# A core's attention and expert kernel: the table of near values stored as 112 and 15 rows behind the fills, and the list steps of three quarters spread over seven heads

## The chip, the cores and the metric

One core of a Trainium2 chip runs the whole kernel. The metric is device time in microseconds of one execution; the figure for a kernel is the median of its runs.

## The reference

The input is 4 sequences of 1024 tokens with 128 channels. A normalised copy goes through attention with 16 heads of 8 channels, whose scores and values have tables by clipped distance, and through a layer of 64 experts beside a shared one; both results are added to the input.

```python
qkv = (x @ w_qkv.T).reshape(B, N, 3, H, hd).transpose(2, 0, 3, 1, 4)
attn = jnp.einsum('bhid,bhjd->bhij', q, k)
attn = attn + jnp.take_along_axis(qL, idx, axis=-1)                    # idx: distance clipped to -31 .. 31
attn = attn + jnp.swapaxes(jnp.take_along_axis(kL, idx, axis=-1), 2, 3)
attn = jax.nn.softmax(attn, axis=-1)
out = jnp.einsum('bhij,bhjd->bhid', attn, v)
out = out + jnp.einsum('inbh,hnd->bhid', S, rpe_v_table)               # S: attention summed by distance
...
_, idx = jax.lax.top_k(scores + gate_b, K)                             # K = 6 of E = 64 experts
pos = jnp.arange(T * K) - starts[se]                                   # place of a token in its expert's list
xb = jnp.zeros((E, CAP, D), xf.dtype).at[se, pos].set(xf[tok], mode='drop')   # CAP = 64 tokens each
```

## The kernel before

The kernel is written engine by engine: each of SP (which only issues transfers), GpSimd, TensorE, ScalarE and VectorE has its own program, and semaphores order them. An engine executes its program in order, so an instruction that waits holds everything behind it on that engine.

**Prologue.** The 4096 tokens go through in 8 groups of 512 (function `group` of each engine). A group projects queries and keys, cuts each into three bf16 parts (ScalarE L1229 to L1244, VectorE L1433 to L1436 and L1415, GpSimd L629 to L636) and SP stores the parts to the DRAM images `q_img` and `k_img` (function `stores`, 16 transfers a group: L400, L455, L456). Groups use two buffers in turn, so ScalarE's first activation of group g, L1229, waits until the stores of group g - 2 have landed (`stacks_out`).

Ahead of these stores SP issues, in this order: the loads (to L418); six stores of the split distance tables, once VectorE has cut them (`tabs_cut`, L395); three stores that build `toe_d`, the table of near values by distance, once VectorE has them (`tv_ready`, L427, L428, L430); the fills, which write zeros into `dq_d` and `aj_d` (L433, L434, L438) and ones into rows of the images (L445, 8 transfers). The third store of `toe_d` takes `Ym`, 127 rows (one for each distance) of 16 pieces of 8 float32. Nothing reads what the fills and table stores have written before the heads begin.

**Heads.** 64 pairs of sequence and head (called heads, h) run one after another as a pipeline over 16 slots s: TensorE computes 128 by 512 scores twice, once to find each row's maximum, which VectorE takes from PSUM (`tops`, L1615, two PSUM banks in turn, for head h + 1), and once for the exponentials of ScalarE (L1277). At s = 0 VectorE joins the maxima (`top`, L1603), which TensorE transposes (L981) at s = 1. At s = 7 VectorE subtracts a part of the bias table (`dq_s`, L1665) once ScalarE has copied it (`ajp`, L1322). At s = 13 it masks `Ym` (L1652) once TensorE has made the near values. After 30 heads the experts run, then the other heads.

**Routing in between.** VectorE also routes the tokens to experts, by quarters q of the tokens, 7 heads for each: `routing(h)` gives (q, j) with h + 3 = 7q + j. At j = 0, 1, 2 `route` does softmax, top 6 and the keys at slots 5, 8, 10, 12, 15; at j = 2, s = 13 TensorE transposes the keys and ScalarE copies them into `KT` (`keys_out`, waits for `list_of` of the quarter before). Then the quarter's list of the 64 best keys is made by eight rounds of `max` (L1537) and `match_replace` (L1539) over 576 columns. These are 16 steps in each of the four quarters, at j = 3 to 6 and the slots in `LISTING`: even ones a `max`, odd ones a `match_replace`, the last a copy of the list into `KT` (L1541; a signal, `halves_ready`, in the last quarter). A step waits for its own end. Quarters 0 to 3 make their lists in heads 0 to 3, 7 to 10, 14 to 17 and 21 to 24. In head 25 the lists are merged, ScalarE first joining the halves at s = 0 (`halves_together`).

In VectorE's program of a slot the order is: `tops`, the work of that slot's own kind, `route` with the list step, then at s = 7 `dq_s`.

Of the kernel before, what the change touches and what calls it, by code (L numbers as in the profile page):

```python
# [34 lines left out]
K_PART = [0, 0, 1, 1, 0, 2]  # L35
Q_PART = [0, 1, 0, 1, 2, 0]
# [3 lines left out]
REACH = SPAN + P - 1  # L40
VARS = 2
DIST = 4 * TILE - 1
# [7 lines left out]
DROW = 1024 + 128  # L50
SLOTS = 16
LAG = 6
LISTING = (3, 5, 6, 7)
PAIR = 2
CHUNKS = 4
PITCH = 1024 + TILE
# [30 lines left out]
def program(nc, x, wqkvg, w_proj, b_proj, rk_far, rq_far, rk_dist, rq_dist, rv_rows, rv_far,  # L87
            gate_b, w13, w2, ws1, ws3, ws2, ident_c, tri_c, kconst_c, vmask_c, slot_c, out):
    B, N, C = x.shape
# [3 lines left out]
    H = 16  # L93
    HD = C // H
# [7 lines left out]
    CAP = 64  # L102
# [4 lines left out]
    with ctx:  # L107
# [82 lines left out]
        at = 0  # L190
# [180 lines left out]
        def rows(t, offset, pattern):  # L371
            return bass.AP(t.tensor, offset, pattern)
# [14 lines left out]
        def _(sp):  # L387
# [21 lines left out]
            for dst, src in ((wq_s, wqkvg), (ws1_s, ws1), (ws3_s, ws3), (wp[:, :], w_proj),  # L409
# [7 lines left out]
            sp.dma_start(vm_s, vmask_c[:, 0:2 * P]).then_inc(w_in, 16)  # L417
            sp.dma_start(rvf_s, rv_far).then_inc(w_in, 16)  # L418

            sp.wait_ge(tabs_cut, 1)  # L420
            parts_out(tab_stack[:, :, 0, :], tprt[:, :, 0, :], K_PART, tabs_out)
            parts_out(tab_stack[:, :, 1, :], tprt[:, :, 1, :], Q_PART, tabs_out)

            sp.wait_ge(zero_set, 1)
            sp.wait_ge(tv_ready, 1)
            edge = (REACH - DIST) // 2
            sp.dma_start(toe_d[:, 0:edge, :].rearrange("h m d -> h (m d)"), Z[0:H, 0:edge * HD]).then_inc(toe_out, 16)  # L427
            sp.dma_start(rows(toe_d, (edge + DIST) * HD, [[8 * HD, edge // 8], [REACH * HD, H], [1, 8 * HD]]),  # L428
                         dq_e[0:edge // 8, :].rearrange("p (h x) -> p h x", h=H)).then_inc(toe_out, 16)
            sp.dma_start(toe_d[:, edge:edge + DIST, :].rearrange("h m d -> m h d"),  # L430
                         Ym[0:DIST, 0:C].rearrange("p (h d) -> p h d", h=H)).then_inc(toe_out, 16)
            for k in range(2):
                sp.dma_start(dq_d[k, :, 0:64], Z[:, 0:64]).then_inc(zeros_out, 16)  # L433
                sp.dma_start(dq_d[k, :, 64 + N:DROW], Z[:, 0:DROW - 64 - N]).then_inc(zeros_out, 16)  # L434
# [6 lines left out]
            for half in range(2):  # L441
                tok = slice(half * (T // 2), (half + 1) * (T // 2))
                ones = Q2[0:H, :, :].rearrange("p a n -> p (a n)").unsqueeze(1).broadcast_to([H, 3, 2 * N])
                for img, row in ((q_img, 48), (q_img, 57), (k_img, 51), (k_img, 54)):
                    sp.dma_start(img[:, row:row + 3, tok], ones).then_inc(ones_out, 16)  # L445

            def stores(g, p, k2):
                tok = bass.ds(g * 512, 512)
# [12 lines left out]
            for p in range(2):  # L461
                sp.wait_ge(stacks_out[p], STORES * (G // 2))
            sp.wait_ge(tabs_out, 96)
            sp.wait_ge(toe_out, 48)
            sp.wait_ge(ones_out, 16 * 8)
            sp.wait_ge(psum_zeroed, 1)

# [898 lines left out]
        def _(dve):  # L1366
            n = [0]

            def step(ins):

                n[0] += 1
                ins.then_inc(dve_step, 1)
                dve.wait_ge(dve_step, n[0])
# [128 lines left out]
            def route(q, j, s):  # L1502

                b8 = slice(QB * q, QB * q + QB)
                blocks = range(QB * q, QB * q + QB)
                if (j, s) == (0, 5):
                    step(dve.tensor_reduce(rmax[:, b8], LG[:, b8, :], AX.X, ALU.max))
                if (j, s) == (0, 10):
                    dve.tensor_tensor(RB, LG[:, b8, :], over_e(rmax[:, b8]), ALU.subtract).then_inc(route_max, 1)
                if (j, s) == (0, 15):  # L1510
                    dve.wait_ge(route_exp, q + 1)
                    step(dve.tensor_reduce(rsum[:, b8], RB, AX.X, ALU.add))
                    step(dve.reciprocal(rsum[:, b8], rsum[:, b8]))
                if (j, s) == (1, 5):
                    dve.tensor_tensor(LG[:, b8, :], RB, over_e(rsum[:, b8]), ALU.mult).then_inc(scores_ready, 1)
                if (j, s) == (1, 10):
                    dve.wait_ge(scores_ready, q + 1)
                    dve.memset(RV66[:, :, E:E + 2], BIG)
                    step(dve.tensor_tensor(RV66[:, :, 0:E], LG[:, b8, :], gb_s[:, :].unsqueeze(1).broadcast_to([P, QB, E]), ALU.add))
                if j == 1 and s in (12, 15):  # L1520
                    for blk in blocks[0:QB // 2] if s == 12 else blocks[QB // 2:QB]:
                        ins = dve.max(top8[:, blk, :], RV66[:, blk - QB * q, :])
                    step(ins)
                if j == 2 and s in (5, 8):
                    for blk in blocks[0:QB // 2] if s == 5 else blocks[QB // 2:QB]:
                        ins = dve.match_replace(RV66[:, blk - QB * q, :], top8[:, blk, :], RV66[:, blk - QB * q, :], -BIG)
                    step(ins)
                if (j, s) == (2, 10):
                    dve.scalar_tensor_tensor(out=RB, in0=RV66[:, :, 0:E], scalar=-BIG, in1=over_e(tcol[:, b8]),
                                             op0=ALU.is_equal, op1=ALU.mult).then_inc(key_ready, 1)  # L1530
                if s in LISTING and 3 <= j:
                    r, replace = divmod(4 * (j - 3) + LISTING.index(s), 2)
                    first = lists[:, 8 * r:8 * r + 8]
                    if r == 0 and not replace:
                        dve.wait_ge(key_read, q + 1)
                    if not replace:
                        step(dve.max(first, KT[:, :]))  # L1537
                    elif r < 7:
                        step(dve.match_replace(KT[:, :], first, KT[:, :], -1.0))  # L1539
                    elif q < 3:  # L1540
                        dve.tensor_copy(KT[:, 0:CAP], lists[:, :]).then_inc(list_of, 1)  # L1541
                    else:
                        dve.sem_inc(halves_ready, 1)

            def merge(r):

# [46 lines left out]
            def iteration(i, c, peeled):  # L1593
                h = 4 * i + c
                on = lambda m: (not peeled) or 0 <= c + m < HEADS
                for s in range(SLOTS):
# [60 lines left out]
                    q_r, j_r = routing(h)  # L1657
                    if q_r is not None:
                        route(q_r, j_r, s)
                    if s == 7 and on(3):  # L1660
                        for part in range(2):
                            dve.wait_ge(aj_high, 2 * h + 7 + part)
                            src = PS[:, 6 + part, :].rearrange("p (a n) -> p a n", n=P)[:, :, 0:DIST]
                            dst = dq_s[:, 512 * part:512 * part + 512].rearrange("p (a n) -> p a n", n=P)[:, :, 0:DIST]
                            dve.tensor_tensor(dst, src, ajp[:, 0, 4 * part:4 * part + 4, 0:DIST],  # L1665
                                              ALU.subtract).then_inc(aj_copied, 1)
# [122 lines left out]
```

## Time and profile before

| | us |
|---|---|
| median of 3 runs | 1510.13 |
| their range | 1498.06 to 1512.44 |
| the profiled execution | 1493.73 |
| its span, first to last instruction | 1491.9 |

| engine | busy us | share of the span |
|---|---|---|
| TensorE (matmul) | 1304.4 | 87% |
| TensorE (weight load) | 865.7 | 58% |
| VectorE | 1155.7 | 77% |
| ScalarE | 802.8 | 54% |
| GpSimd | 538.6 | 36% |

In the profile PE is TensorE, PEld its weight load, DVE VectorE, ACT ScalarE, POOL GpSimd, SPq the queue of transfers that SP issues. PEclk is the clock granted to TensorE as a share of the full one. A letter L with a number is a line of the kernel. Where a wait ended is inferred from semaphores; "issue" is time in which the engine waited for nothing that the profile shows. A share is an average over stages with different limits, so the rows below are taken by stage.

### The profile page before, as it was taken

The numbers are of one execution on the slowest core, as the hardware profiler recorded it, in microseconds if no ns is written. First come the engines' busy times: TensorE is split into PE (matmuls) and PEld (weight loads), VectorE is DVE, ScalarE is ACT, GpSimd is POOL, SyncE is SP. The second block draws the span as 40 slices with busy tenths as digits, with TensorE's granted clock in tenths as the row PEclk, the third lists the DMA queues.
The fourth block names the chain that finished last, engine by engine and source line by source line (L and its number), as shares of the span: only waits on it lengthen the run. The fifth ranks groups of instructions, "written<-read, shape, count | busy, mean of one in ns | idle before, by whom it ended". The sixth has DMA issues, their size and how long they took to land.

```text
span 1491.9 us, 67619 instructions
## 1 busy us (share of the span) xinstructions
PE 1304.4 (87%) x29626; PEld 865.7 (58%) x29626; DVE 1155.7 (77%) x2468; ACT 802.8 (54%) x1408; POOL 538.6 (36%) x555
## 2 busy tenths in 40 slices
PE   2548459899999999999899899999999999999997
PEld 1324226566666656656566766666666666666665
DVE  7448358788799888989887558888888888888882
ACT  1224215565466556656556236666666666666654
POOL 2325312222222222222234514444445544444533
PEclk9869656999899999999999759999999999999999
DMA  4575476677677767768677648988988988888762
GB/s 99 101 174 151 136 199 199 183 227 214 181 211 208 209 180 197 223 181 212 181 199 210 197 127 216 240 217 210 234 222 235 232 230 225 217 226 222 191 166 80
DMA packets 261511, 289.53 MB, mean 194 GB/s; under 512 B 42409, under 2 KB 193058, under 8 KB 261392
## 3 DMA queue, kind: packets, MB, share of 16 engines
q1 hardware_dynamic: 147520, 230.91, 54.4%
q10 hardware_dynamic: 102400, 50.35, 14.9%
q0 software_dynamic: 11472, 6.83, 3.5%
q8 instruction: 57, 0.93, 0.3%
q14 instruction: 62, 0.51, 0.1%
HBM read 173.84 MB, written 116.43 MB: 195 GB/s over the span
## 4 chain that ended last, share of the span: by engine, by line
PE 51%; DVE 25%; DMA 7%; issue 7%; SPq 5%; ACT 3%; POOL 1%; DVEq 1%; ACTq 0%; POOLq 0%
PE PS L727 46%; DVE tops L1615 12%; DVE dq_s L1665 5%; DMA WT<-aj_d 4%; PE PS L1086 2%; ACT ajp L1322 2%; SPq L433 2%; DVE lists L1537 1%; SPq L400 1%; DVE KT L1539 1%; PE PS L1074 1%; DMA dq_s<-dq_d 1%; DVEq L1620 1%; DVE mx L1610 1%; SPq L445 1%
## 5 line engine op out<-in xcount | busy, mean ns | idle before, releaser
L1277 ACT ACTIVATE PT<-PS 128x512 f32<-128x512 f32 x1024 | 593.1, 597 | 429.0 <-PE PS L727 412.8
L1615 DVE TRANSPOSE_TENSOR_REDUCE tops<-PS 128x16 f32<-128x512 f32 x1024 | 687.7, 701 | 89.7 <-PE PS L727 76.2
L727 PE MATMUL PS<-Q,K 65*32 65x512 bf16 (+29 forms) x11904 | 647.1, 324 | 59.3 <-DVE tops L1615 41.7
L727 PEld LDWEIGHTS PS<-Q,K 65*32 65x32 bf16 (+1 forms) x11904 | 292.3, 98 | 268.7 <-DVE tops L1615 110.9
L668 POOL COPY WP<-PT 128x768 f32<-128x768 f32 x128 | 105.5, 824 | 676.9 <-PE PS L727 662.8
L727 PE MATMUL PS<-PT,Vst 128*9 128x256 f32 (+7 forms) x7552 | 326.4, 288 | 0.6 <-ACT PT L1277 0.3
L727 PE MATMUL PS<-WT,eye 96*32 96x96 bf16 (+2 forms) x4352 | 280.0, 207 | 9.8 <-DMA WT<-aj_d 7.6
L727 PEld LDWEIGHTS PS<-PT,Vst 128*9 128x9 f32 x7552 | 167.9, 92 | 60.8 <-issue 13.0
L727 PEld LDWEIGHTS PS<-WT,eye 96*32 96x32 bf16 x4352 | 171.3, 100 | 38.1 <-DMA WT<-aj_d 10.6
L687 POOL TENSOR_TENSOR ajp<-dq_s,ajp 128x508 bf16<-128x508 f32 x128 | 147.9, 1155 | 10.4
L1665 DVE TENSOR_TENSOR dq_s<-PS,ajp 128x508 f32<-128x508 f32 x128 | 82.9, 685 | 71.8 <-ACT ajp L1322 71.4
L656 POOL DMA_INDIRECT acc_d<-XNA,tok_i x64 | 100.9, 1576 | 57.2 <-DMA acc_d<-XNA,tok_i 50.2
L727 PEld LDWEIGHTS PS<-WP,TOE 128*64 128x64 f32 x3072 | 102.5, 147 | 16.8 <-issue 16.8
L727 PE MATMUL PS<-WP,TOE 128*64 128x64 f32 (+1 forms) x3072 | 111.1, 233 | 1.0 <-issue 1.0
L685 POOL CAST ajp<-dq_s 128x508 bf16<-128x508 f32 x128 | 81.7, 638 | 65.0 <-DVE dq_s L1665 65.0
L1086 PE MATMUL PS<-ident,dq_s 127*128 127x127 f32 x512 | 85.3, 292 | 15.2 <-DMA dq_s<-dq_d 15.2
L1322 ACT ACTIVATE ajp<-PS 128x508 bf16<-128x508 f32 x128 | 76.4, 597 | 37.5 <-PE PS L727 37.0
L727 PE MATMUL PS<-PT,WT 128*88 128x512 f32 (+2 forms) x128 | 57.1, 641 | 44.8 <-ACT TOE L1234 29.5
L1317 ACT ACTIVATE dq_e<-PS 128x1024 f32<-128x1024 f32 x64 | 65.5, 1024 | 30.4 <-PE PS L727 30.4
L1086 PEld LDWEIGHTS PS<-ident,dq_s 127*128 127x128 f32 x512 | 57.1, 148 | 32.3 <-issue 32.3
L1652 DVE TENSOR_TENSOR Ym<-PS,ymask 128x512 f32<-128x512 f32 x64 | 44.2, 691 | 31.5 <-PE PS L727 30.7
L727 PEld LDWEIGHTS PS<-PT,WT 128*88 128x88 f32 (+2 forms) x128 | 16.8, 161 | 71.9 <-issue 34.9
(205 smaller groups left out, 1049.5 us busy)
## 6 DMA issues: line engine op xcount, KB each, us to landing
aj_d<-ajp SPq DMA_DIRECT2D x256, 192.0 KB
WT<-aj_d ACTq DMA_DIRECT2D x256, 192.0 KB, 5.3
dq_d<-dq_e SPq DMA_DIRECT2D x64, 512.0 KB, 5.1
dq_s<-dq_d SPq DMA_DIRECT2D x64, 512.0 KB
TOE<-toe_d SPq DMA_DIRECT2D x33, 768.0 KB, 6.0
Q<-q_img SPq DMA_DIRECT2D x128, 120.0 KB
K<-k_img SPq DMA_DIRECT2D x128, 120.0 KB
q_img<-PT SPq DMA_DIRECT2D x48, 128.0 KB, 2.4
```

Source lines behind the costliest of these rows:

```text
L656: pool.indirect_dma_start(out=acc_d, out_offset=bass.IndirectOffsetOnAxis(ap=tok_i[:, 1 + half, n:n + 1], axis=0), in_=Y[:, n, :], in_offs ...
L668: pool.tensor_copy(WP[:, 4 * part:4 * part + 4, :], src).then_inc(win_in[part], 1)
L685: pool.tensor_copy(low[:, 0], r1).then_inc(aj_mid, 1)
L687: pool.tensor_tensor(low[:, 1], r1, low[:, 0], ALU.subtract).then_inc(aj_parts, 1)
L727: return pe.matmul(o, l, r, start=start, stop=stop, skip_group_check=True)
L1086: pe.matmul(PS[:, bank, a * P:a * P + DIST], dq_s[0:DIST, J * P:(J + 1) * P], ident[0:DIST, 0:DIST], start=a == 0, stop=False, is_transpos ...
L1277: act.activation(PT[:, TILE + N * J + 512 * half:TILE + N * J + 512 * half + 512], PS[:, 2 + u % 2, :], ACT.Exp).then_inc(s2_read, 1)
L1317: act.activation(dq_e[:, :], MISC, ACT.Copy).then_inc(dq_copied, 1)
L1322: act.activation(ajp[:, 0, 4 * part:4 * part + 4, 0:DIST], PS[:, 6 + part, :].rearrange("p (a n) -> p a n", n=P)[:, :, 0:DIST], ACT.Copy). ...
L1615: dve.tensor_reduce(tops[:, (h + 1) % 2, s // 2, 16 * (s % 2):16 * (s % 2) + 16], PS[:, s % 2, :].rearrange("p (c i) -> p c i", i=TILE), A ...
L1652: dve.tensor_tensor(Ym[:, :].rearrange("p (m x) -> p m x", x=8), PS[:, 6, :].rearrange("p (m x) -> p m x", x=8), ymask[:, :].unsqueeze(1). ...
L1665: dve.tensor_tensor(dst, src, ajp[:, 0, 4 * part:4 * part + 4, 0:DIST], ALU.subtract).then_inc(aj_copied, 1)
```

## The change

There are two parts. In SP's prologue the fills move ahead of the table stores, and the store of the 127 rows of `Ym` becomes two transfers, of 112 and of 15 rows; the semaphore `toe_out` then counts to 64. In VectorE's heads the list steps leave `route` for a function of their own, called right behind it, and their slots change. For quarters 0 to 2 twelve steps stand at slots 5, 7, 12 of the heads j = 3 to 6, two more (the last but one round's `max` and `match_replace`) at slots 7 and 12 of the next head, the last `max` at slot 7 of the one after, and the copy at slot 12 of the third; these three heads are j = 0, 1, 2 of the next quarter. The last quarter keeps four steps a head, at slots 5, 7, 12, 15.

```diff
-LISTING = (3, 5, 6, 7)
+LAST_LIST = [(j, s) for j in range(3, 7) for s in (5, 7, 12, 15)]
+LIST = [(j, s) for j in range(3, 7) for s in (5, 7, 12)] + [(7, 7), (7, 12), (8, 7), (9, 12)]
...
+        def list_step(h, s):
+            q, j = divmod(h + 3, 7)
+            if q == 3 and (j, s) in LAST_LIST:
+                return q, LAST_LIST.index((j, s))
+            if 0 <= q < 3 and (j, s) in LIST:
+                return q, LIST.index((j, s))
+            if 0 <= q - 1 < 3 and (j + 7, s) in LIST:
+                return q - 1, LIST.index((j + 7, s))
+            return None, None
...
-            sp.wait_ge(tabs_cut, 1)
-            parts_out(tab_stack[:, :, 0, :], tprt[:, :, 0, :], K_PART, tabs_out)
-            parts_out(tab_stack[:, :, 1, :], tprt[:, :, 1, :], Q_PART, tabs_out)
             sp.wait_ge(zero_set, 1)
-            sp.wait_ge(tv_ready, 1)
-            edge = (REACH - DIST) // 2
...
-            sp.dma_start(toe_d[:, edge:edge + DIST, :].rearrange("h m d -> m h d"),
-                         Ym[0:DIST, 0:C].rearrange("p (h d) -> p h d", h=H)).then_inc(toe_out, 16)
             for k in range(2):
                 sp.dma_start(dq_d[k, :, 0:64], Z[:, 0:64]).then_inc(zeros_out, 16)
...
+            sp.wait_ge(tabs_cut, 1)
+            parts_out(tab_stack[:, :, 0, :], tprt[:, :, 0, :], K_PART, tabs_out)
+            parts_out(tab_stack[:, :, 1, :], tprt[:, :, 1, :], Q_PART, tabs_out)
+
+            sp.wait_ge(tv_ready, 1)
+            edge = (REACH - DIST) // 2
...
+            for a, b in ((0, 112), (112, DIST)):
+                sp.dma_start(toe_d[:, edge + a:edge + b, :].rearrange("h m d -> m h d"),
+                             Ym[a:b, 0:C].rearrange("p (h d) -> p h d", h=H)).then_inc(toe_out, 16)
...
-                if s in LISTING and 3 <= j:
-                    r, replace = divmod(4 * (j - 3) + LISTING.index(s), 2)
...
+            def list_of_quarter(q, at):
+                r, replace = divmod(at, 2)
+                first = lists[:, 8 * r:8 * r + 8]
+                if r == 0 and not replace:
+                    dve.wait_ge(key_read, q + 1)
+                if not replace:
+                    step(dve.max(first, KT[:, :]))
+                elif r < 7:
+                    step(dve.match_replace(KT[:, :], first, KT[:, :], -1.0))
+                elif q < 3:
+                    dve.tensor_copy(KT[:, 0:CAP], lists[:, :]).then_inc(list_of, 1)
+                else:
+                    dve.sem_inc(halves_ready, 1)
...
                     if q_r is not None:
                         route(q_r, j_r, s)
+                    q_l, at = list_step(h, s)
+                    if q_l is not None:
+                        list_of_quarter(q_l, at)
...
-                    dve.wait_ge(toe_out, 48)
+                    dve.wait_ge(toe_out, 64)
```

## Rows read from the trace of the kernel before

**Rows 1.** SP's queue, timeline: start us, duration us, engine, line, operation, count

```profile
15.05 0.27 SPq L418 DMA_DIRECT2D ew<-in_rv_far  x1
...
23.54 3.19 SPq L395 DMA_DIRECT2D tab_stack<-ew  x6
...
31.18 0.27 SPq L430 DMA_DIRECT2D toe_d<-Ym  x1
...
31.49 22.29 SPq L433 DMA_DIRECT2D dq_d<-PT  x1
...
74.41 6.87 SPq L400 DMA_DIRECT2D q_img<-PT  x6
...
87.26 3.76 SPq L400 DMA_DIRECT2D q_img<-PT  x6
```

**Rows 2.** ScalarE, timeline, L1229 of groups 1, 2, 6, 7; brackets: idle before

```profile
43.44 0.60 ACT L1229 ACTIVATE PT<-PS 128x512 f32<-128x512 f32 x1 [1.28 <-PE PS L727]
...
88.71 0.60 ACT L1229 ACTIVATE PT<-PS 128x512 f32<-128x512 f32 x1 [35.15 <-issue]
...
136.92 0.60 ACT L1229 ACTIVATE PT<-PS 128x512 f32<-128x512 f32 x1 [1.28 <-PE PS L727]
...
148.31 0.60 ACT L1229 ACTIVATE PT<-PS 128x512 f32<-128x512 f32 x1 [1.28 <-PE PS L727]
```

**Rows 3.** DMA view of the stretch 31.5 to 53 us

```profile
DMA packets 2106, 0.12 MB, mean 6 GB/s; under 512 B 2103, under 2 KB 2103, under 8 KB 2106
```

**Rows 4.** windows, heads 7-33: length; PE, PEld, DVE, ACT, POOL busy; PEclk, DMA share, GB/s

```profile
362.89:384.87 21.98, 20.27 (x455) 13.37 (x449) 17.62 (x36) 11.57 (x20) 5.12 (x6) 0.84 0.73 208
...
406.91:425.88 18.97, 17.25 (x459) 11.40 (x453) 17.42 (x35) 11.54 (x20) 5.13 (x6) 1.00 0.75 194
...
425.88:444.10 18.22, 17.25 (x459) 11.40 (x453) 16.71 (x34) 11.52 (x20) 5.12 (x6) 1.00 0.69 193
...
462.48:480.38 17.90, 17.14 (x449) 11.51 (x449) 16.72 (x41) 11.44 (x21) 5.48 (x7) 1.00 0.70 201
...
933.15:950.42 17.27, 16.96 (x459) 11.43 (x453) 14.68 (x29) 11.44 (x20) 8.21 (x8) 1.00 0.98 247
```

**Rows 5.** waits of PE in head 7 (362.89 to 384.87 us)

```profile
PE PS L727 <- DVE tops L1615: 1.6, 2, 1.4
```

**Rows 6.** windows, one us in head 7, columns as in rows 4

```profile
378.00:379.00 1.00, 1.00 (x24) 0.55 (x13) 0.73 (x2) 0.60 (x1) 0.00 (x0) 0.50 0.76 175
```

**Rows 7.** DMA view of 10 to 100 us, issues: KB each, us to landing

```profile
tab_stack<-ew SPq DMA_DIRECT2D x6, 64.0 KB, 1.7
```

**Rows 8.** GpSimd, timeline, last cut of group 0

```profile
44.69 1.03 POOL L636 TENSOR_TENSOR TOE<-WP,zcol 64x512 bf16<-64x512 f32 x1
```

**Rows 9.** lines L1537 and L1539: duration ns min/median/max, first and last start

```profile
L1537 DVE MAX8 lists<-KT x32: 717/740/762, 224.0 to 704.4; 128x8 f32<-128x576 f32 x32
...
L1539 DVE MATCH_REPLACE8 KT<-lists,KT x28: 735/738/740, 226.4 to 703.0; 128x576 f32<-128x576 f32 x28
```

**Rows 10.** VectorE, timeline, head 33 from s = 6 to the subtraction

```profile
939.32 1.31 DVE L1615 TRANSPOSE_TENSOR_REDUCE tops<-PS 128x16 f32<-128x512 f32 x2 [0.23 <-PE PS L727]
941.51 1.29 DVE L1665 TENSOR_TENSOR dq_s<-PS,ajp 128x508 f32<-128x508 f32 x2 [0.88 <-ACT ajp L1322]
```

**Rows 11.** VectorE, timeline, the subtraction of head 7

```profile
372.96 1.28 DVE L1665 TENSOR_TENSOR dq_s<-PS,ajp 128x508 f32<-128x508 f32 x2
```

**Rows 12.** VectorE, timeline, the subtraction of head 10

```profile
435.21 1.27 DVE L1665 TENSOR_TENSOR dq_s<-PS,ajp 128x508 f32<-128x508 f32 x2
```

**Rows 13.** VectorE, timeline, head 12, the work at s = 12 and 15

```profile
475.99 0.57 DVE L1522 MAX8 yg<-ew 128x8 f32<-128x66 f32 x4
...
479.71 0.57 DVE L1522 MAX8 yg<-ew 128x8 f32<-128x66 f32 x4
```

**Rows 14.** waits of PE in head 12 (462.48 to 480.38 us)

```profile
PE PS L981 <- DVE top L1603: 0.6, 1, 0.6
PE PS L727 <- DVE tops L1615: 0.2, 1, 0.2
```

More of the change, by code:

```diff
@@ L418, in _ @@
             sp.dma_start(rvf_s, rv_far).then_inc(w_in, 16)
-            sp.wait_ge(tabs_cut, 1)
-            parts_out(tab_stack[:, :, 0, :], tprt[:, :, 0, :], K_PART, tabs_out)
-            parts_out(tab_stack[:, :, 1, :], tprt[:, :, 1, :], Q_PART, tabs_out)
             sp.wait_ge(zero_set, 1)
-            sp.wait_ge(tv_ready, 1)
-            edge = (REACH - DIST) // 2
-            sp.dma_start(toe_d[:, 0:edge, :].rearrange("h m d -> h (m d)"), Z[0:H, 0:edge * HD]).then_inc(toe_out, 16)
-            sp.dma_start(rows(toe_d, (edge + DIST) * HD, [[8 * HD, edge // 8], [REACH * HD, H], [1, 8 * HD]]),
-                         dq_e[0:edge // 8, :].rearrange("p (h x) -> p h x", h=H)).then_inc(toe_out, 16)
-            sp.dma_start(toe_d[:, edge:edge + DIST, :].rearrange("h m d -> m h d"),
-                         Ym[0:DIST, 0:C].rearrange("p (h d) -> p h d", h=H)).then_inc(toe_out, 16)
             for k in range(2):
@@ L445, in _ @@
                     sp.dma_start(img[:, row:row + 3, tok], ones).then_inc(ones_out, 16)
+            sp.wait_ge(tabs_cut, 1)
[3 more added lines that the diff above has]
+            edge = (REACH - DIST) // 2
+            sp.dma_start(toe_d[:, 0:edge, :].rearrange("h m d -> h (m d)"), Z[0:H, 0:edge * HD]).then_inc(toe_out, 16)
+            sp.dma_start(rows(toe_d, (edge + DIST) * HD, [[8 * HD, edge // 8], [REACH * HD, H], [1, 8 * HD]]),
+                         dq_e[0:edge // 8, :].rearrange("p (h x) -> p h x", h=H)).then_inc(toe_out, 16)
+            for a, b in ((0, 112), (112, DIST)):
+                sp.dma_start(toe_d[:, edge + a:edge + b, :].rearrange("h m d -> m h d"),
+                             Ym[a:b, 0:C].rearrange("p (h d) -> p h d", h=H)).then_inc(toe_out, 16)
             def stores(g, p, k2):
@@ L463, in _ @@
             sp.wait_ge(tabs_out, 96)
-            sp.wait_ge(toe_out, 48)
+            sp.wait_ge(toe_out, 64)
             sp.wait_ge(ones_out, 16 * 8)
@@ L1530, in route @@
                                              op0=ALU.is_equal, op1=ALU.mult).then_inc(key_ready, 1)
-                if s in LISTING and 3 <= j:
-                    r, replace = divmod(4 * (j - 3) + LISTING.index(s), 2)
[L1533 to L1543, printed above, removed]
+            def list_of_quarter(q, at):
[11 more added lines that the diff above has]
+                    dve.sem_inc(halves_ready, 1)
             def merge(r):
```

## The prediction

> **What bounds the kernel now.** I read three things in this order: the prologue (the projections, 20 to 165 us) by the timelines of SP's queue and of ScalarE, then the time per head by windows from one L1603 to the next, then the waits inside single heads.
>
> In the prologue a group of 512 tokens takes 11.39 us (136.92 to 148.31), but group 2 starts 88.71 - 43.44 = 45.27 us after group 1, with ScalarE idle for 35.15 us [rows 2]. ScalarE there waits for `stacks_out[0]`, the stores of group 0, which SP starts only at 74.41 [rows 1]. SP is late because of one instruction: the fill that follows `toe_d<-Ym` takes 22.29 us to issue [rows 1]. In that stretch 2106 packets pass, nearly all under 512 B, at 6 GB/s [rows 3]. `toe_d<-Ym` is 127 rows of 16 pieces of 32 B, 2032 pieces; 22.29 / 2032 is 11 ns each, one after another. A store of the same bytes from 128 rows (`tab_stack<-ew`, 64 KB) lands in 1.7 us [rows 7]. So the 127-row store is drained serially, and everything on SP stands behind it.
>
> In the heads TensorE sets the pace: a head with no routing work lasts 17.27 us with 16.96 us of matmul [rows 4]. Heads with list steps last longer: head 9 (four steps) 18.97, head 10 (three and a short copy) 18.22, head 7 (four) 21.98 [rows 4]. In head 7 TensorE waits 1.4 us in one piece for `tops` [rows 5], and some 2 us later its granted clock is 0.50, the 1.2 GHz level, where it was 1.00 [rows 6]; the mean of the head is 0.84 [rows 4]. All nine four-step heads of quarters 1 to 3 have that wait (1.0 in one of them); five last about 22 us with the drop (7, 8, 14, 16, 21), four 18.97 without it. So a drop costs 21.98 - 18.97 = 3.0 us.
>
> **The change, part A: SP's order and the split store.** SP ends its loads at 15.05 + 0.27 = 15.3 [rows 1]. The fills come next; the semaphores that they wait for are set by memsets among the first instructions of GpSimd and VectorE, so nothing holds them. Before, they ran from 53.78 (the end of the 22.29) to 74.41, 20.6 us, and the one that stood behind the table needs some 0.4 of its own (single issues take 0.27 to 0.53 [rows 1]): 21.0. They now end at 36.4. Then the waits for `tabs_cut` and `tv_ready` are met, since SP was past both by 31.18 before [rows 1]. Six table stores take 3.19, four `toe_d` stores 4 x 0.3 = 1.2 [rows 1]: 40.8. The 112 rows hold 1792 pieces, the 15 rows 240. Bounds from the rows: spread over 16 engines 2032 x 11 ns / 16 = 1.4 us; all serial, 22.3 us again. I take the first, as the 128-row store is the nearest row in bytes [rows 7]: 42.2. The stores of group 0 took 74.41 to 87.26 = 12.85 behind the fills' backlog [rows 1], and I let them take that again: 55.0. Their data is long ready: the last piece of group 0 is cut at 44.69 + 1.03 = 45.7 [rows 8]. Landing adds about 2: 57.0. Without any hold ScalarE would start group 2 at 43.44 + 11.39 = 54.8 [rows 2]; it starts at 57.0. Five more groups of 11.39 bring group 7 to 114.0, against 148.31: **34.3 us** less. Bounds: 36.5 if nothing holds group 2; 32 if the 15 rows alone go serially (240 x 11 ns = 2.6). All that follows the prologue moves with it. The wait of VectorE for `toe_out` (64 instead of 48) comes one head before head 0, 80 us later.
>
> The Trainium skill (DMA: Bandwidth & Descriptors, Why a DMA increments its semaphore by 16 and not by 1) says that a transfer runs on the largest number of engines up to 16 that divides the slowest dimension of both sides: one for 127 rows, 16 for 112, 15 for 15. The one-after-another packets of the trace agree for 127; no row of this case shows 112 or 15, and by this rule the sum is the 34.3 above. The same page (Rules for kernel authors) says that splitting a transfer into partition halves gains nothing, since both use the same engines; by that the 22.3 us stay, and the sum would be 11.2 (the first rival).
>
> **Part B: where the list steps sit.** A step is 0.74 us [rows 9], 0.77 with the gap behind it. The work stays the same, 15 steps and a copy per quarter (the last quarter ends in a signal). What a step costs follows from the subtraction at s = 7 (`dq_s`, L1665), behind which four `tops` run back to back on VectorE. It starts 8.36 us after the head's start in a plain head (941.51 - 933.15), 10.07 in head 7 [rows 11], 9.33 in head 10 [rows 12]: shifts of 1.71 and 0.97, and the undropped heads are longer by 1.70 and 0.95. So a head grows by the shift. A plain head holds 0.23 + 0.88 = 1.11 us of VectorE idle time ahead of it from s = 5 on [rows 10]. With steps at s = 5 and 7 alone the shift is 2 x 0.77 - 1.11 = 0.43.
>
> For s = 12 and 15, head 12 is the nearest: it has 0.57 us of work at s = 12 and again at s = 15 [rows 13]; TensorE waits 0.2 for `tops`, and 0.6 for `top` at the next head's start [rows 14]. So I price s = 12 at 0.2 (bounds 0 and 0.77) and s = 15 at its full 0.8.
>
> New list head of quarters 0 to 2: 17.27 + 0.43 + 0.2 = 17.9. Quarters 1 and 2 save 3 x (18.97 - 17.9) + (18.22 - 17.9) = 3.5 each. They give back in the next three heads: s = 7 beside that head's own s = 5 step, 2 x 0.3; s = 12, 0.2; the copy 0.1: 0.9. Net 2.6 each. Quarter 0 (heads 0 to 3) has its first head and a half at the low clock, where VectorE is seldom late: I take 1.5. Quarter 3 keeps four steps a head: 17.27 + 0.43 + 0.2 + 0.8 = 18.7, saving 3 x 0.27 and 0.3 in the last, 1.1. Together 2 x 2.6 + 1.5 + 1.1 = **7.8 us**. Bounds: all steps free, about 21 (the excess over 17.27 of the list heads without drops: two quarters of 6.05, one of 6, some 3 in quarter 0); each of 15 at its full 0.77, 11.6 instead of 6.05 a quarter, a loss of some 15.
>
> The drops: 1.4 us waits become about 0.5. Head 10, with the 0.97 shift, and its like have no drop in four. I let four of five go: 4 x 3.0 = **12.0 us** (bounds 0 and 15).
>
> Moved waits: ScalarE's `keys_out` at s = 14 needs the copy that VectorE now makes at s = 12 of the same head; the exponentials queue behind it, VectorE would have to be two slots late. `halves_together` at head 25 needs a signal that now comes at s = 15 of head 24 rather than s = 7; ScalarE is busy 11.5 of a head's 17.3 us [rows 4], so up to 0.7 us there costs nothing.
>
> **Sum.** 34.3 + 7.8 + 12.0 = 54.1 from the profiled execution's 1493.7: 1439.6. The runs shown lie above their profile, by 4.3 (lowest) to 16.4 (median). More drops in those runs would do that (four more are 12 us), and the change takes such drops too, so I add 4: **1444**.
>
> **Rivals.** (1) *The 112 rows aren't spread.* The 22.3 us stall stays, now ahead of group 0's stores: 40.8 + 22.3 + 12.85 + 2 = 78.0, a gain of 10.7 in place of 34.3: 1444 + 23.6 = 1468. For it: no row shows a spread of 32 B pieces. Against: 64 KB from 128 rows. Chance 0.09. (2) *The drops stay*, because waits of 0.5 to 0.8 suffice: 1444 + 12 = 1456. For it: four of nine 1.4 us waits had no drop, so the wait alone doesn't decide. Against: head 10 and its like. Chance 0.12. (3) *SP becomes the bound of the prologue*: if every group's stores took 12.85, groups 3 to 7 would run at that instead of 11.39: 5 x 1.46 = 7.3, so 1451. Against: group 6 takes 11.39 and ScalarE waits only for TensorE ahead of groups 6 and 7 [rows 2]. Chance 0.05. (4) *Slower:* each of the 22 heads that gets a step at s = 7 now has a short wait, and each brings a drop of 3.0 us: 66, and as much again if the steps at s = 12 or 15 do so too. From (34.3 + 7.8 + 15) / 3.0 = 19 drops on the change loses; 22 give 1503 by the profiled sum, 44 some 1570. Against: heads 10 and 12 run at 1.00 with waits of 0.6 and more. Chance 0.03. (5) *The time won is given back* to a transfer further on, as aj_d's windows: against it, a head lasts 17.27 with a DMA share of 0.98 [rows 4]; 1480 to 1500. Chance 0.04.
>
> The forecast has 0.67. The range runs from 1423 (36.5 + 21 + 15 off the profiled time, 1421, which would need all three bounds) to 1470, which takes in rivals 1 to 3. About 1%, 15 us, is what a measurement of this kernel can tell from none. Faster by more than that: 0.93 (forecast, rivals 1 to 3); within: 0.05 (most of 5, the low end of 4); slower: 0.02.
>
> **What would show it.** SP's timeline: no issue over 3 us after the `toe_d` stores, group 0's stores from about 42 us. ScalarE's third L1229 near 57 in place of 88.71, the last near 114 in place of 148.31. Head 8 near 17.9, head 22 near 18.7, head 11 near 18.9. `dq_s` 8.8 us after the start of a list head. TensorE's longest wait for `tops` at most 0.7, clock 1.00 from head 3 to 24 but for one head. A third L1229 after 70, or list heads still at 22 us, would make it wrong.

## The result and the profile after

The changed kernel takes 1447.19 us in the median of 10 runs (1427.96 to 1454.62), the kernel before 1508.10 (1497.00 to 1516.64): a ratio of 0.956, interval 0.9506 to 0.9614. That ratio is taken over the fast executions of each kernel alone; the two medians by themselves give 0.960. The profiled execution took 1443.19 us, its span 1441.4. In the new file L1229 of ScalarE is L1244, L1615 of VectorE is L1632, L1665 is L1685, L1603 is L1620, and L727 of TensorE is L742.

SP's queue after the change (timeline: start us, duration us, engine, line, operation, count), against [rows 1]:

```profile
15.26 0.35 SPq L435 DMA_DIRECT2D dq_d<-PT  x1
...
34.78 6.24 SPq L408 DMA_DIRECT2D tab_stack<-ew  x6
...
42.14 1.21 SPq L459 DMA_DIRECT2D toe_d<-Ym  x2
43.40 3.81 SPq L413 DMA_DIRECT2D q_img<-PT  x6
...
53.18 4.94 SPq L413 DMA_DIRECT2D q_img<-PT  x6
```

The fills now run from 15.26 to 34.73. The two stores of the near values issue in 1.21 us where the one of 127 rows held the queue for 22.29. The stores of group 0 start at 43.40 in place of 74.41. On ScalarE, groups 1, 2 and 7 (timeline; brackets: idle before), against [rows 2]:

```profile
42.57 0.60 ACT L1244 ACTIVATE PT<-PS 128x512 f32<-128x512 f32 x1 [1.28 <-PE PS L742]
...
56.28 0.60 ACT L1244 ACTIVATE PT<-PS 128x512 f32<-128x512 f32 x1 [3.59 <-issue]
...
112.11 0.60 ACT L1244 ACTIVATE PT<-PS 128x512 f32<-128x512 f32 x1 [1.28 <-PE PS L742]
```

Of the hold of 35.15 us ahead of group 2 some 2.3 are left (56.28 less 42.57 and one group of 11.39), and group 7 starts 36.2 us earlier. Next the windows of heads 8, 9, 11 and 22, of the stretch with the expert stage, and of head 36, in which no routing is left (columns as in [rows 4]):

```profile
347.43:365.03 17.60, 17.04 (x460) 11.52 (x453) 16.62 (x34) 11.41 (x20) 5.07 (x6) 1.00 0.72 206
365.03:382.55 17.52, 16.92 (x456) 11.37 (x452) 16.58 (x34) 11.44 (x20) 5.13 (x6) 1.00 0.90 244
...
400.12:418.98 18.86, 17.66 (x461) 11.50 (x453) 18.17 (x37) 12.52 (x22) 6.26 (x7) 1.00 0.91 232
...
601.70:619.78 18.08, 17.00 (x449) 11.48 (x449) 17.21 (x35) 11.40 (x21) 5.06 (x7) 1.00 0.67 185
...
732.01:814.51 82.50, 75.13 (x885) 58.90 (x875) 43.93 (x109) 24.49 (x53) 32.11 (x33) 0.69 0.59 164
...
925.47:942.75 17.28, 16.98 (x459) 11.44 (x453) 14.68 (x29) 11.41 (x20) 8.22 (x8) 1.00 0.81 209
```

A list head of quarters 1 and 2 lasts 17.5 to 17.8 us, where one of four steps took 18.97, or 22 with a drop of the clock. The last one, head 17, is the exception: 18.54, with TensorE waiting 0.96 us for a transfer (`Q<-mparts`). Every head from 3 to 28 is granted 1.00. What VectorE does in head 8 around the subtraction (timeline), and for how long TensorE waits there (waits: us in total, times, longest):

```profile
353.87 1.31 DVE L1632 TRANSPOSE_TENSOR_REDUCE tops<-PS 128x16 f32<-128x512 f32 x2
355.11 0.72 DVE L1554 MAX8 lists<-KT 128x8 f32<-128x576 f32 x1
355.86 1.28 DVE L1685 TENSOR_TENSOR dq_s<-PS,ajp 128x508 f32<-128x508 f32 x2
```

```profile
PE PS L742 <- DVE tops L1632: 0.6, 2, 0.3
```

The subtraction starts 8.43 us after the head's start (355.86 - 347.43), where head 7 of before had 10.07 [rows 11] and a plain head 8.36 [rows 10]; the longest wait falls from 1.4 [rows 5] to 0.3.

By stretch, in the two profiled executions:

| stretch | before, us | after, us | change |
|---|---|---|---|
| ahead of head 0 | 220.09 | 183.64 | -36.5 |
| heads 0 to 3 | 84.62 | 88.67 | +4.1 |
| heads 4 to 6 | 58.18 | 57.35 | -0.8 |
| heads 7 to 24 | 351.80 | 325.87 | -25.9 |
| heads 25 to 28 | 80.86 | 76.48 | -4.4 |
| head 29 with the expert stage | 77.50 | 82.50 | +5.0 |
| heads 30 to 62 | 579.42 | 586.93 | +7.5 |
| rest | 39.4 | 40.0 | +0.5 |
| span | 1491.9 | 1441.4 | -50.5 |

So the prologue and heads 7 to 24, the list heads of quarters 1 to 3 with those between them, give 62.4 us. The other stretches, heads 0 to 3 with the list of quarter 0 among them, take 11.9 of it back in this pair of executions; the experiments look at whether that is the change's doing.

### The profile page after: what moved, and what is told of

Same layout as the page of the kernel before. It is cut to its first block, busy times and chain, and to the rows that moved or that the text cites. A ratio compares the mean times of both kernels' runs of the same rounds, so it can differ in the third digit from the quotient of the medians.

```text
span 1441.4 us, 67616 instructions
## 1 busy us (share of the span) xinstructions
PE 1297.5 (90%) x29626; PEld 863.0 (60%) x29626; DVE 1153.6 (80%) x2468; ACT 802.2 (56%) x1408; POOL 538.1 (37%) x555
## 4 chain that ended last, share of the span: by engine, by line
PE 49%; DVE 25%; DMA 10%; issue 6%; SPq 5%; ACT 3%; DVEq 1%; POOL 1%; ACTq 0%; POOLq 0%
PE PS L742 45%; DVE tops L1632 13%; DMA WT<-aj_d 6%; DVE dq_s L1685 4%; PE PS L1101 2%; DMA Q<-mparts 1%; ACT ajp L1337 1%; SPq L413 1%; DMA dq_s<-dq_d 1%; DVEq L1637 1%; PE PS L1089 1%; DVE lists L1554 1%; SPq L447 1%; DVE mx L1627 1%; DVE KT L1556 1%
## 5 line engine op out<-in xcount | busy, mean ns | idle before, releaser
L1632 DVE TRANSPOSE_TENSOR_REDUCE tops<-PS 128x16 f32<-128x512 f32 x1024 | 688.0, 701 | 83.7 <-PE PS L742 69.7
L742 PE MATMUL PS<-Q,K 65*32 65x512 bf16 (+29 forms) x11904 | 643.8, 323 | 45.2 <-DVE tops L1632 29.8
L742 PEld LDWEIGHTS PS<-Q,K 65*32 65x32 bf16 (+1 forms) x11904 | 291.9, 98 | 250.2 <-DVE tops L1632 96.9
L742 PE MATMUL PS<-PT,Vst 128*9 128x256 f32 (+7 forms) x7552 | 324.6, 287 | 0.3 <-ACT PT L1292 0.3
L742 PE MATMUL PS<-WT,eye 96*32 96x96 bf16 (+2 forms) x4352 | 279.6, 207 | 12.2 <-DMA WT<-aj_d 9.8
L742 PEld LDWEIGHTS PS<-PT,Vst 128*9 128x9 f32 x7552 | 167.9, 92 | 61.1 <-issue 13.0
L742 PEld LDWEIGHTS PS<-WT,eye 96*32 96x32 bf16 x4352 | 170.2, 100 | 41.5 <-DMA WT<-aj_d 13.5
L1685 DVE TENSOR_TENSOR dq_s<-PS,ajp 128x508 f32<-128x508 f32 x128 | 83.1, 685 | 74.1 <-ACT ajp L1337 73.5
L742 PE MATMUL PS<-WP,TOE 128*64 128x64 f32 (+1 forms) x3072 | 103.7, 224 | 1.0 <-issue 1.0
L742 PEld LDWEIGHTS PS<-WP,TOE 128*64 128x64 f32 x3072 | 95.3, 138 | 15.5 <-issue 15.5
L1101 PE MATMUL PS<-ident,dq_s 127*128 127x127 f32 x512 | 87.6, 298 | 14.8 <-DMA dq_s<-dq_d 14.8
L742 PE MATMUL PS<-PT,WT 128*88 128x512 f32 (+2 forms) x128 | 53.7, 608 | 15.3 <-DVE Ym L1504 6.4
L742 PE MATMUL PS<-Qd,tabq 71*128 71x512 bf16 x128 | 42.1, 413 | 14.7 <-DMA tabq<-tab_stack 8.8
```

Source lines behind the costliest of these rows:

```text
L742: return pe.matmul(o, l, r, start=start, stop=stop, skip_group_check=True)
L1101: pe.matmul(PS[:, bank, a * P:a * P + DIST], dq_s[0:DIST, J * P:(J + 1) * P], ident[0:DIST, 0:DIST], start=a == 0, stop=False, is_transpos ...
L1632: dve.tensor_reduce(tops[:, (h + 1) % 2, s // 2, 16 * (s % 2):16 * (s % 2) + 16], PS[:, s % 2, :].rearrange("p (c i) -> p c i", i=TILE), A ...
```

## The experiments

**The theory**: two independent gains. One store of 127 rows drained piece by piece and held SP, and with it group 2; four list steps ahead of the subtraction put VectorE 1.7 us behind, TensorE waited 1.4 us in one piece, and the clock fell. **The rivals**: for the prologue, that the order of SP's issues alone does it, or that any split does; for the lists, that the work of VectorE itself, wherever it stands, costs the time, and that the drops have nothing to do with the waits.

**SP's part alone** (the list steps back in their old slots):

```diff
-LAST_LIST = [(j, s) for j in range(3, 7) for s in (5, 7, 12, 15)]
-LIST = [(j, s) for j in range(3, 7) for s in (5, 7, 12)] + [(7, 7), (7, 12), (8, 7), (9, 12)]
+LAST_LIST = [(j, s) for j in range(3, 7) for s in (3, 5, 6, 7)]
+LIST = LAST_LIST
```

> Only SP's part: the fills ahead of the table stores, the store of 127 rows as 112 and 15; the list steps stay at slots 3, 5, 6, 7. My theory (the two parts add up): group 2 starts near 56 us instead of 88.7, head 0 some 36 us earlier, list heads still 18.97 or 22 us; 36 us less in all, ratio 0.976 (0.966 to 0.986). Rival (the heads or the expert stage eat what the prologue gains): head 0 is 36 us earlier, but the total falls by less than 15 us, ratio above 0.99.

Measured: 1474.24, ratio 0.9845 (0.9792 to 0.9897), the profiled execution 1459.94. Head 0 starts at 182.62, 37.5 us earlier. Group 2 on ScalarE, and then the windows of heads 8 and 9:

```profile
54.37 0.60 ACT L1244 ACTIVATE PT<-PS 128x512 f32<-128x512 f32 x1 [1.36 <-PE PS L742]
```

```profile
342.20:364.22 22.02, 20.30 (x459) 13.26 (x453) 17.68 (x35) 11.62 (x20) 5.11 (x6) 0.84 0.67 191
364.22:383.19 18.97, 17.25 (x459) 11.40 (x453) 17.42 (x36) 11.54 (x20) 5.12 (x6) 1.00 0.75 193
```

The whole gain of the prologue is there, with group 2 waiting for nothing but TensorE, and the list heads are the old ones, drops included.

**The lists alone** (SP's part and the one store of 127 rows as before):

> Only VectorE's part: list steps at their new slots, SP's prologue as before. My theory: group 2 starts at 88 to 89 us; list heads of quarters 1 and 2 last 17.5 to 17.8, those of quarter 3 18.1 to 18.5, no drop of the granted clock in them; 20 to 25 us less in all, ratio 0.985 (0.978 to 0.992). Rival (drops come with any wait of half a microsecond): list heads near 20.6 with a clock of 0.85, total as before, ratio 0.995 to 1.01.

Measured: 1476.36, ratio 0.984 (0.9789 to 0.9891). Group 2 on ScalarE, and head 8:

```profile
88.21 0.60 ACT L1242 ACTIVATE PT<-PS 128x512 f32<-128x512 f32 x1 [34.92 <-issue]
```

```profile
379.23:396.83 17.60, 17.03 (x460) 11.51 (x453) 16.63 (x34) 11.41 (x20) 5.06 (x6) 1.00 0.74 207
```

The old hold, and the new list heads (17.5 to 17.8). Heads 11, 13 and 17 have a drop in this execution; in 11 and 17 TensorE had waited for a transfer, 1.3 us (`WT<-aj_d`) and 2.3 us (`Q<-mparts`). So each part does its own and neither needs the other. By the medians they save 28.2 and 26.1 us, 54.3 together, against 60.9 for the whole.

**The split at SP's old place, and the new order with one store of 127 rows:**

```diff
-            sp.dma_start(toe_d[:, edge:edge + DIST, :].rearrange("h m d -> m h d"),
-                         Ym[0:DIST, 0:C].rearrange("p (h d) -> p h d", h=H)).then_inc(toe_out, 16)
+            for a, b in ((0, 112), (112, DIST)):
+                sp.dma_start(toe_d[:, edge + a:edge + b, :].rearrange("h m d -> m h d"),
+                             Ym[a:b, 0:C].rearrange("p (h d) -> p h d", h=H)).then_inc(toe_out, 16)
```

is all of the first (with 64 in place of 48 in the two waits); the second is SP's part alone with these lines the other way round.

> Only the store is split into 112 and 15 rows, at its old place ahead of the fills; lists as before. My theory (the 127 rows were drained one after another, 112 and 15 are not): no issue above 3 us behind the store; fills end at 31.5 + 1.4 + 21 = 54, group 0's stores 12.9 and landing 2 later, group 2 starts near 69 us, 20 us earlier than before. Rival (pieces of 32 B are slow however they are spread, the place of the fills is what counts): the 22 us stall stays, group 2 at 88 to 89.

> Only the order: fills ahead of the table stores, the store still 127 rows in one; lists as before. My theory: a stall of some 22 us now stands behind the store, ahead of group 0's stores: 42 + 22 + 10 to 13 + 2 = 76 to 79 us for group 2's start, 10 to 12 us earlier than before. Rival (order alone is enough, the drain passes beside the stores): group 2 near 57 us.

Measured: 1486.36 and 1485.62, one execution each. SP and ScalarE of the split alone:

```profile
31.42 1.25 SPq L431 DMA_DIRECT2D toe_d<-Ym  x2
```

```profile
66.67 0.60 ACT L1230 ACTIVATE PT<-PS 128x512 f32<-128x512 f32 x1 [13.58 <-issue]
```

and of the order alone:

```profile
42.02 25.51 SPq L413 DMA_DIRECT2D q_img<-PT  x6
```

```profile
74.95 0.60 ACT L1243 ACTIVATE PT<-PS 128x512 f32<-128x512 f32 x1 [21.46 <-issue]
```

Group 2 starts 22.0 us earlier by the split alone and 13.8 by the order alone (66.67 and 74.95 us, where I expected about 69 and 76 to 79); together 32.4 to 34.3, since once the stall is gone only the fills hold it (13.58 us idle in the first), and once the fills are ahead only the stall does (21.46 in the second). In the second the stall is seen once more, now on the instructions behind it: six stores take 25.51 in place of 3.8.

**Another split**: 113 and 14 rows, nothing else changed.

```diff
-            for a, b in ((0, 112), (112, DIST)):
+            for a, b in ((0, 113), (113, DIST)):
```

> The changed kernel with the store cut into 113 and 14 rows instead of 112 and 15. My theory (rows are dealt to engines only in equal shares, so a prime number of rows goes through one engine): 113 x 16 = 1808 pieces one after another, 1808 x 11 ns = 20 us; the issue behind the store stalls some 19 to 20 us and group 2 starts at 72 to 74 us. Rival (any cut into two transfers, or a smaller one, is enough): no stall, group 2 at 56 us as with 112 and 15.

Measured: 1460.95, one execution.

```profile
41.77 19.96 SPq L459 DMA_DIRECT2D toe_d<-Ym  x2
```

```profile
73.03 0.60 ACT L1244 ACTIVATE PT<-PS 128x512 f32<-128x512 f32 x1 [20.39 <-issue]
```

One row more and the stall is back. 113 rows are 1808 pieces, and 19.96 / 1808 is again 11 ns each. A split as such gains no more than the 2.3 us of the rows taken out; it is the count of rows that matters.

**The tables behind group 0's stores** (is the time that they take ahead of them, 6.24 + 2.3, worth having?):

```diff
+                if g == 0:
+                    sp.wait_ge(tabs_cut, 1)
+                    parts_out(tab_stack[:, :, 0, :], tprt[:, :, 0, :], K_PART, tabs_out)
+                    parts_out(tab_stack[:, :, 1, :], tprt[:, :, 1, :], Q_PART, tabs_out)
+                if g == 1:
+                    sp.wait_ge(tv_ready, 1)
...
```

(behind the stores of these groups in the loop over them; the four `toe_d` stores follow the last wait).

> The changed kernel with the six table stores behind the stores of group 0 and the four toe_d stores behind those of group 1. My theory: group 0's stores start at 35 us, right behind the fills, and ScalarE no longer waits ahead of group 2: it starts at 54 instead of 56.3, and everything after some 2.3 us earlier; the timing can't tell 2 us, ratio 0.95 to 0.975. Rival (the fills' backlog, not SP's order, holds group 2): it stays at 56 us.

Measured: 1444.24, ratio 0.9607 (0.9521 to 0.9694). SP and ScalarE:

```profile
35.89 5.50 SPq L413 DMA_DIRECT2D q_img<-PT  x6
...
47.57 3.19 SPq L408 DMA_DIRECT2D tab_stack<-ew  x6
```

```profile
54.43 0.60 ACT L1244 ACTIVATE PT<-PS 128x512 f32<-128x512 f32 x1 [1.28 <-PE PS L742]
```

It does what was meant, group 2 is held by TensorE alone, and by time it can't be told from the change: the 2 us at stake are under what runs vary by. The tables take 3.19 here and 6.24 straight behind the fills, so it is the fills' backlog that they paid for.

**The change once more**, as the yardstick of the runs that follow:

> The changed kernel once more, for the ratio beside the other runs of this chip and for what differs from one execution to the next. My theory: group 2 starts at 56.3, list heads of quarters 1 and 2 last 17.5 to 17.8 again, but the length of the low-clock stretches in heads 0 to 2 and in the expert stage (82.5 us in the first profile) and the late heads above 17.3 fall elsewhere or differ by some us, as they are not the change's. Ratio 0.95 to 0.965. Rival (the change itself costs the 13 us after head 28): the expert stage again 82 to 83 us and the heads behind it again 8 us above the kernel before.

Measured: 1443.31, ratio 0.9686 (0.9547 to 0.9824), above the 0.95 to 0.965 that I expected, with an interval that holds both. Head 8 and the stretch with the expert stage:

```profile
353.16:370.77 17.61, 17.04 (x461) 11.49 (x453) 16.64 (x35) 11.41 (x20) 5.08 (x7) 1.00 0.73 209
...
740.89:821.96 81.07, 72.75 (x885) 57.04 (x875) 44.06 (x110) 24.50 (x53) 32.05 (x33) 0.73 0.59 166
```

Most list heads repeat to 0.02 us. Other stretches don't: heads 0 to 3 (mean clock 0.66 to 0.71) took 94.1 here and 88.67 in the first profile, heads 30 to 62 581.4 and 586.93. Over the 13 profiles taken, with and without either part, the stretch with the expert stage lasts 77.5 to 87.6 us, and before's 77.5 is the shortest; heads 30 to 62 last 576.0 to 588.5. That is why the pair of profiles shows 50.5 and the medians 60.9: before's profiled execution lay 14.4 us under its median, after's 4.0. The rival's figures (82 to 83, and 8 us above the kernel before) don't come again: 81.07, and 2.0 above. That the change costs a little there isn't ruled out.

**Steps over 320 instead of 576 columns**, in the new slots and in the old ones. Which of the two matters, the work or its place?

```diff
-                    step(dve.max(first, KT[:, :]))
+                    step(dve.max(first, KT[:, 0:CAP + 256]))
-                    step(dve.match_replace(KT[:, :], first, KT[:, :], -1.0))
+                    step(dve.match_replace(KT[:, 0:CAP + 256], first, KT[:, 0:CAP + 256], -1.0))
```

The second has the slots (3, 5, 6, 7) of SP's part alone as well.

> The changed kernel with list steps over 320 columns instead of 576; it leaves out half of each quarter's new keys, so the lists are not the reference's. A step then takes about 0.45 us (from 0.14 for 66 columns and 0.74 for 576). My theory (a step costs only what exceeds VectorE's idle time ahead of the subtraction, 1.11 us): two steps of 0.47 fit, so list heads of quarters 1 and 2 last 17.3 to 17.4 instead of 17.5 to 17.8; quarter 3, with a step at slot 15, 17.6 to 17.8 instead of 18.1 to 18.5. Rival (the heads are longer for another reason, such as the late copies of aj_d): they stay at 17.5 to 17.8.

> SP's part as changed, the list steps at their old slots 3, 5, 6, 7, but over 320 columns instead of 576; half of each quarter's new keys is left out, so the lists are not the reference's. My theory (the length of TensorE's wait brings the drop, not the number or the place of the steps): four steps of 0.5 us shift the subtraction by some 0.6 instead of 1.71, four-step heads last 17.7 to 18.0, with no drop of the clock in heads 7 to 10, 14 to 17, 21 to 24. Rival (four steps in a bunch bring it): about half of the nine four-step heads three us longer, at a clock near 0.85.

Measured: 1434.04 and 1426.17, one execution each. The step in the first (line L1554: min/median/max ns, first and last start), and its head 8:

```profile
L1554 DVE MAX8 lists<-KT x32: 450/452/454, 188.5 to 640.2; 128x8 f32<-128x320 f32 x32
```

```profile
337.81:355.15 17.34, 16.98 (x460) 11.45 (x454) 15.84 (x35) 11.41 (x20) 5.06 (x6) 1.00 0.72 209
```

Head 8 of the second, and TensorE's waits in it:

```profile
335.92:353.82 17.90, 17.07 (x459) 11.51 (x453) 16.35 (x36) 11.44 (x20) 5.07 (x6) 1.00 0.73 199
```

```profile
PE PS L742 <- DVE tops L1632: 0.8, 2, 0.6
```

Three short steps spread over a head fit into VectorE's idle time but for 0.06 us (17.34 against 17.28). In quarter 3, with four steps, heads 21 to 23 take 17.88 to 18.34, above the 17.6 to 17.8 expected. Four short steps bunched move the subtraction by 0.64 and the head grows by the same; the longest wait is 0.6, and none of the 12 list heads has a drop. So bunching costs what doesn't fit ahead of the subtraction, and it costs the clock only where the wait grows long.

**The wait made long again**: in the new slots, two more maxima are taken, for nothing, ahead of the step at s = 7.

```diff
+                if s == 7 and at < 12:
+                    step(dve.max(first, KT[:, :]))
+                    step(dve.max(first, KT[:, :]))
```

> The changed kernel with the max repeated twice more at slot 7 of heads j = 3 to 6 (the same result, written again), so that four steps of 0.77 stand ahead of the subtraction. My theory: shift 4 x 0.77 - 1.11 = 2.0, TensorE waits 1.6 to 1.8 in one piece, those heads last 19.2 to 19.5 without a drop, and the drops are back: in 3 to 7 of heads 7 to 10 and 14 to 17 (22 us and more, clock near 0.85). Rival (drops came with the old slots or with the code, not with the wait): 19.2 to 19.5 in all eight, clock 1.00.

Measured: 1486.15, one execution. Heads 8 and 15, and the waits in head 8:

```profile
348.74:372.68 23.94, 21.44 (x457) 14.06 (x453) 18.70 (x36) 11.54 (x21) 5.11 (x6) 0.79 0.54 148
...
497.02:516.43 19.41, 17.23 (x468) 11.61 (x459) 18.14 (x36) 11.43 (x20) 5.12 (x6) 1.00 0.73 183
```

```profile
PE PS L742 <- DVE tops L1635: 2.5, 2, 1.9
```

With such a wait of 1.9 us in one piece (1.6 to 1.8 expected) the drops are back, in 9 of 11 list heads (7 to 10, 14, 16, 17, 21, 22); heads 15 and 23 had the work without the drop and last 19.41 and 20.00. The wait makes the drop likely, not sure.

**The steps at s = 5, 10 and 12** (quarter 3: 5, 7, 10, 12): takes the step off s = 7, whose place is just ahead of the subtraction, and puts it ahead of the last of the four `tops` that follow the subtraction.

```diff
-LAST_LIST = [(j, s) for j in range(3, 7) for s in (5, 7, 12, 15)]
-LIST = [(j, s) for j in range(3, 7) for s in (5, 7, 12)] + [(7, 7), (7, 12), (8, 7), (9, 12)]
+LAST_LIST = [(j, s) for j in range(3, 7) for s in (5, 7, 10, 12)]
+LIST = [(j, s) for j in range(3, 7) for s in (5, 10, 12)] + [(7, 7), (7, 12), (8, 7), (9, 12)]
```

> The changed kernel with the list steps of heads j = 3 to 6 at slots 5, 10, 12 instead of 5, 7, 12 and in the last quarter at 5, 7, 10, 12 instead of 5, 7, 12, 15. My theory (only what stands ahead of the subtraction beyond 1.11 us, and what delays the maxima at slot 15, costs): quarters 1 and 2 at 17.3 to 17.5, quarter 3 at 17.6 to 17.8, some 5 us less than the change, ratio to the kernel before 0.003 below that of the change, which the timing hardly tells. Rival (a step inside the run of four maxima at slots 8 to 11 delays TensorE as much): quarters 1 and 2 at 17.6 to 18.0.

Measured: 1441.60, ratio 0.9656 (0.9499 to 0.9813): by time it can't be told from the change (1443.31 and 0.9686 beside it). Head 8, its subtraction, and TensorE's waits:

```profile
344.53:362.57 18.04, 17.22 (x459) 11.45 (x449) 17.09 (x35) 11.51 (x20) 5.06 (x7) 1.00 0.72 202
```

```profile
353.06 1.29 DVE L1685 TENSOR_TENSOR dq_s<-PS,ajp 128x508 f32<-128x508 f32 x2 [0.40 <-ACT ajp L1337]
```

```profile
PE PS L996 <- DVE top L1620: 0.5, 1, 0.5
PE PS L742 <- DVE tops L1632: 0.2, 1, 0.2
```

My expectation missed. The heads last 17.8 to 18.05 (head 17, which waits for a transfer, 18.44), not 17.3 to 17.5; the rival's 17.6 to 18.0 came nearer. VectorE has 0.40 us of idle time to spare ahead of the subtraction, yet head 8 is 0.77 longer than a plain one, a whole step. TensorE doesn't wait inside the run of four `tops`, as the rival had it, but at the next head's start, for `top`, which the steps at s = 10 and 12, both behind the subtraction, make late. So there is no common store of idle time in a head: some 1.1 us stand ahead of the subtraction [rows 10], and behind it some 0.77 by my estimate (two steps of 0.77 there grow the head by 0.77; one alone, as the next section works out, by nothing), and what one stretch doesn't use is lost to the other.

## Why the prediction was right, and where not

The forecast was 1444, the median 1447.19, in its range. The close total owes something to terms that cancel. Term by term:

**Prologue, 34.3 predicted, 36.5 measured.** The order of events was right: no stall behind the `toe_d` stores, the fills' end at 34.73 (36.4 predicted), group 0's stores at 43.40 (42.2), group 2 at 56.28 (57.0), group 7 at 112.11 (114.0). Two terms were mis-sized against each other. The fills' backlog was charged to group 0's stores, 12.85 for their issue, with 3.19 for the tables ahead of them; it is the tables that pay it (6.24), and group 0's stores take 53.18 - 43.40 = 9.8. From the end of group 0's stores to group 2's start it is 3.1 us (56.28 - 53.18), where 2 was predicted. In the first experiment group 2 starts at 54.37 and waits for TensorE alone, and head 0 comes 37.5 us earlier; the bound for no hold at all was 36.5.

**The store.** For 112 rows no row stood ahead; 1.4 us was taken as the bound for an even spread, and the two stores issue in 1.21. The rule that the prediction cites holds for the three counts tried; others weren't. The Trainium skill (DMA: Bandwidth & Descriptors, Why a DMA increments its semaphore by 16 and not by 1) has a transfer use the largest number of engines up to 16 that divides its slowest dimension: 16 for 112 rows, one for 127 and for 113. The trace agrees with 22.29 us for 127, 19.96 for 113 (with 14 more rows), 1.21 for 112 with 15. The advice of the Trainium skill against splitting a transfer over partitions (the same page, Rules for kernel authors), the ground of the first rival beside the missing row, is given for halves that both use all 16 engines. It doesn't hold for this store: split at 112 it takes 21 us off the queue, split at 113 only 2.3.

**List heads, 17.9 predicted, 17.5 to 17.8 measured.** Against a plain head of 17.28 they grow by 0.2 to 0.5 rather than 0.63. Both terms were too high, and the sign for the subtraction missed as well: it starts 8.65 us after the start of head 7 and 8.43 after that of head 8, not 8.8. In head 8 that is a shift of 0.07 beside a growth of 0.32, so counted from VectorE's own start a head doesn't grow by the shift. Counted on TensorE it is plainer. The transposition of `top` in heads 8 and 9 (timeline):

```profile
347.80 0.29 PE L996 MATMUL PS<-ident,top 128*32 128x128 f32 x1
...
365.35 0.28 PE L996 MATMUL PS<-ident,top 128*32 128x128 f32 x1
```

From one such transposition to the next, heads 7 to 10 and 14 to 16 take 17.54 to 17.57, 0.28 above a plain head. That is the shift of 0.29 in head 7, the first of its quarter: two steps ahead of the subtraction cost 0.28, not 0.43, which leaves nothing for the step at s = 12, where 0.2 was predicted. That step takes idle time instead: at its start, behind head 7's step, head 8 has 0.12 us of it on VectorE, a plain head 0.32. The price of s = 15 in quarter 3, 0.8, was measured at 0.5 to 0.9: heads 22 and 23 at 18.08 and 18.37, head 21 at 18.48 (18.7 predicted), against 17.6 without it. What the next heads give back, 0.9 a quarter, was 0.4 and 0.2 (heads 11 to 13 and 18 to 20). Together quarters 1 to 3 gain 10.6 without the drops, where 6.3 was predicted: the direction was right, and the price of a list head was set too high. Quarter 0's term of 1.5 could not be seen: heads 0 to 3 lie in a stretch at a low clock and vary by more than that.

**Drops, 12.0 predicted, 15.4 measured.** All five went, not four: heads 7, 8, 14, 16 and 21 lasted 110.2 us, five undropped ones 94.9. The link from the wait to the drop, argued ahead from five cases of nine, now stands on more. Old four-step heads with about 1.4 us: 20 drops of 36 in four profiles. A wait of 1.9: 9 of 11. List heads with 0.6 at most: none, but for head 17, which dropped in three of the five profiles with the new slots. There TensorE waits 1.4 to 2.5 us for a transfer (`Q<-mparts`), not for VectorE. No sharp threshold follows: heads 6, 13 and 20, whose longest wait is 0.8 (above the 0.7 that the prediction allowed) in three pieces of 1.7 in all, dropped in 8 of 39 cases.

**The 4 us added** for runs above their profile came out as 4.0 (1447.19 - 1443.19), but the reason given, more drops in the runs than in the profile, isn't shown. In the four profiles with the old slots 4 to 6 of the nine four-step heads dropped, which is 3 us either way, while before's runs lie 14.4 above their profile. That the forecast came so near is in part luck: the prologue and heads 7 to 24 gave 8.3 us more than the 54.1 predicted, the pair of profiles 3.6 less.

**The rivals.** (1) A 112-row store that isn't spread: fell, 1.21 us. (2) Drops that stay at short waits: fell in the list heads, for heads 6, 13 and 20 there is something in it. (3) SP as the bound of the prologue: fell, groups 3 to 7 follow one another at 11.40. (4) Slower by new drops: fell, all heads from 3 to 28 at 1.00. (5) Time given back later: heads 29 to 62 did take 12.5 us more in this pair of profiles, but such stretches vary so without the change; the named terms sum to 62.4 and the medians differ by 60.9, which leaves little to give back.

**What stays open**: the first experiment's median saves 28.2 us (its interval reaches to 31), while its trace shows 37.5 won ahead of head 0. Its stretch with the expert stage took 87.4 us, 9.9 more than before's; whether an earlier start has a part in that, or chance alone, these runs don't tell.

## What to carry to other kernels

When a queue stands still, count the pieces and divide: an even price per piece, one after another, points to a store whose count of rows doesn't spread, and cutting it into counts that do (112 and 15 here) may be all that it needs. Price a step that is moved on an engine by the stretch it lands in, up to the next instruction that others wait for, and not by the idle time of the whole loop body. Several short delays cost less than one long one of the same sum where a long wait of TensorE brings its clock down as well.

## What the runs showed of the hardware

A store of 32 B pieces went from 1.2 to 20 us by one row, 112 to 113, and it isn't the store's own issue that shows it when it stands alone: the next issue on the queue does (25.51 us for six stores that take 3.8). MAX8 takes 0.45 us over 320 columns, 0.74 over 576 [rows 9], 0.14 over 66 (four in 0.57 [rows 13]). Of TensorE's clock: after one wait of 1.9 us the window of head 8 shows 0.79 on the mean, 4.5 us lost over the 19.41 of a head with the same work at 1.00, while three waits of 1.7 us in all mostly passed without a drop. And stretches of one kernel differ by several us from one execution to the next (heads 0 to 3 by 5.4 in two profiles of the change), so that a profile is read by its stretches, and a gain by medians.
